# CoPE cross-attention: where two table products stand in TensorE's order, and which engine adds the curve's first value to the maximum

### Which function is being tuned?

```python
gates = sigmoid(attn_logits)
pos = flip(cumsum(flip(gates, -1), -1), -1)
pos = minimum(pos, npos_max - 1)                   # 64 positions
pos_ceil, pos_floor = ceil(pos), floor(pos)        # as integers
logits_int = einsum('bhqd,dn->bhqn', query, pos_emb)
w = pos - pos_floor
cope = take_along_axis(logits_int, pos_ceil) * w + take_along_axis(logits_int, pos_floor) * (1.0 - w)
scores = softmax(logits + cope(Q, logits, pos_emb), axis=-1)
out = einsum('bhqk,bhkd->bhqd', scores, V)
```

### What does the change do?

In slot 2 TensorE makes the first table product right after the logits, in slot 3 the second, also right after the logits; before, both stood in slot 3, ahead of the turned maximum and behind it. ScalarE copies them out in the same slots, and the waits that guard `gate_ps` follow the new order. VectorE no longer adds the curve's first value to the maximum; TensorE turns `start_at` and the maximum by two products that are summed in PSUM, the first of which does not wait for the maximum.

```diff
@@ -756,7 +756,7 @@
             sem(f"c_s{n}") for n in ("tablesb", "gate", "lift", "anchorsb", "over", "base", "exp", "norm"))
         s_edge, s_anchor, s_near, s_hot, s_muxed, s_start, s_prod, s_peak, s_rowmax, s_less, s_rden = (
             sem(f"c_s{n}") for n in ("edge", "anchor", "near", "hot", "muxed", "start", "prod", "peak", "rowmax", "less", "rden"))
-        s_chain, s_placed, s_add, s_held, s_top = (sem(f"c_s{n}") for n in ("chain", "placed", "add", "held", "top"))
+        s_chain, s_placed, s_add, s_held = (sem(f"c_s{n}") for n in ("chain", "placed", "add", "held"))
 
         block = open_block(nc, ctx, sems)
         quads_in_all = B * HEADS * 2
@@ -887,9 +887,10 @@
             def tables(i, n):
                 if n == 0:
                     pe.wait_ge(s_qka, 32 * (i + 1))
-                    after(pe, s_anchorsb, i)
+                    after(pe, s_gate, 8 * i)
                 else:
                     pe.wait_ge(s_tablesb, 2 * i + 1)
+                    after(pe, s_anchorsb, i)
                 nc.tensor.matmul(gate_ps[:, :], knots[:, 8 * n:8 * n + 8, :].rearrange("p m a -> p (m a)"), q_a[:, :],
                                  start=True, stop=True).then_inc(s_tableps, 1)
 
@@ -901,8 +902,10 @@
                 key = GATE_ORDER[n]
                 nc.tensor.matmul(gate_ps[:, :], k_a[:, key * 128:(key + 1) * 128], q_a[:, :], start=True, stop=True).then_inc(s_gateps, 1)
 
-            def places(i, s):
+            def places(i, s, kept=None):
                 pe.wait_ge(s_gate, 8 * i + 8)
+                if kept is not None:
+                    pe.wait_ge(s_tablesb, kept)
                 pe.wait_ge(s_chain, LINKS * (i + 1))
                 nc.tensor.matmul(gate_ps[:, :], before[:, :], place[s][:, 7, :], start=True, stop=False)
                 nc.tensor.matmul(gate_ps[:, :], upto[:, :], place[s][:, 4, :], start=False, stop=True).then_inc(s_placeps, 1)
@@ -949,9 +952,10 @@
                 mm.then_inc(s_scored, 1)
 
             def turn_peak(n, x):
+                after(pe, s_norm, n)
+                nc.tensor.matmul(soft_ps[:, 0:128], start_at[x][:, :], ident[:, :], start=True, stop=False)
                 pe.wait_ge(s_peak, n + 1)
-                after(pe, s_norm, n)
-                nc.tensor.matmul(soft_ps[:, 0:128], peak[x][:, :], ident[:, :], start=True, stop=True).then_inc(s_peakps, 1)
+                nc.tensor.matmul(soft_ps[:, 0:128], peak[x][:, :], ident[:, :], start=False, stop=True).then_inc(s_peakps, 1)
 
             def bases(n, x):
                 pe.wait_ge(s_rowmax, n + 1)
@@ -970,8 +974,8 @@
             def piece(i, t, at):
                 if t < 2 and at < 4 and not final(i):
                     gates(i + 1, 4 * t + at)
-                elif t == 3 and at in (1, 2) and not final(i, 2):
-                    tables(i + 2, at - 1)
+                elif t > 1 and at == 0 and not final(i, 2):
+                    tables(i + 2, t - 2)
 
             def step(i, s):
                 ahead = not final(i)
@@ -1002,7 +1006,7 @@
                         bases(n - 1, 1 - x)
                     piece(i, t, 3)
                     if t == 2 and ahead:
-                        places(i + 1, 1 - s)
+                        places(i + 1, 1 - s, None if final(i, 2) else 2 * i + 5)
 
                     def between():
                         if t == 2 and ahead:
@@ -1019,6 +1023,7 @@
                 gates(0, n)
             places(0, 0)
             turn_anchor(0)
+            pe.wait_ge(s_anchorsb, 1)
             for n in range(2):
                 tables(1, n)
             pick(0, 0, 0, lambda: None)
@@ -1085,8 +1090,8 @@
                     def aside(at):
                         if t < 2 and ahead:
                             gate(i + 1, 1 - s, 4 * t + at)
-                        elif t == 3 and at in (1, 2) and not final(i, 2):
-                            keep_table(i + 2, at - 1)
+                        elif t > 1 and at == 0 and not final(i, 2):
+                            keep_table(i + 2, t - 2)
 
                     aside(0)
                     if two:
@@ -1212,9 +1217,7 @@
 
             def top(n, x):
                 dve.wait_ge(s_scored, n + 1)
-                nc.vector.tensor_reduce(peak[x][:, :], score_ps[:, :, :].rearrange("p k q -> p q k"), AX.X, ALU.max).then_inc(s_top, 1)
-                dve.wait_ge(s_top, n + 1)
-                nc.vector.tensor_tensor(peak[x][:, :], peak[x][:, :], start_at[x][:, :], ALU.add).then_inc(s_peak, 1)
+                nc.vector.tensor_reduce(peak[x][:, :], score_ps[:, :, :].rearrange("p k q -> p q k"), AX.X, ALU.max).then_inc(s_peak, 1)
 
             def top_row(n, x):
                 dve.wait_ge(s_peakps, n + 1)
```

### What does the profiler show before the change?

One profiled execution on the slowest core, in us unless ns is written; L12 is line 12 of the kernel. 1 busy time (PEld: TensorE's weight loads), 2 busy tenths in 40 slices (PEclk: granted clock), 3 DMA queues, 4 the chain that ended last, 5 costly groups with the idle time before them and its releaser, 6 DMA issues. The chain is left out here.

```text
span 13689.2 us, 172386 instructions
## 1 busy us (share of the span) xinstructions
PE 11636.6 (85%) x54902; PEld 7795.5 (57%) x54902; DVE 7724.8 (56%) x14164; ACT 4384.1 (32%) x7378; POOL 6636.8 (48%) x5384
## 2 busy tenths in 40 slices
PE   8777899986688888888888888888888888888745
PEld 3555333334366666666666666666666666666521
DVE  0111444432266676667667766666667666666533
ACT  0011233321133333333333333333333333333210
POOL 0000000000077777777777777777777777777500
PEclk9789999987799999999999999999999999999866
DMA  3111222221111111111111111111111111111123
GB/s 76 47 46 43 74 76 76 76 65 61 58 38 40 42 42 38 39 42 41 40 38 41 42 42 37 40 42 41 40 38 42 41 41 37 40 42 41 36 70 104
DMA packets 1054791, 669.07 MB, mean 49 GB/s; under 512 B 804354, under 2 KB 846082, under 8 KB 1054738
## 3 DMA queue, kind: packets, MB, share of 16 engines
q1 hardware_dynamic: 981010, 659.99, 16.7%
q10 hardware_dynamic: 73728, 8.42, 0.4%
HBM read 482.28 MB, written 185.60 MB: 49 GB/s over the span
## 5 line engine op out<-in xcount | busy, mean ns | idle before, releaser
L1311 POOL TENSOR_TENSOR c_total<-c_total,c_over 128x384 f32<-128x384 f32 (+3 forms) x3584 | 3402.5, 949 | 400.0 <-DVE c_over L1211 123.0
L929 PE MATMUL c_pickps<-c_table,c_hot 128*128 128x112 f32 x16384 | 3311.4, 374 | 267.0 <-DVE c_hot L1180 258.8
L929 PEld LDWEIGHTS c_pickps<-c_table,c_hot 128*128 128x128 f32 x16384 | 3187.7, 223 | 529.8 <-issue 523.4
L1188 DVE COPY_PREDICATED c_pickps<-c_upper,c_pickps 128x256 f32<-128x256 uint32 (+1 forms) x1024 | 798.9, 826 | 2176.3 <-PE c_pickps L929 2176.3
L1278 POOL IOTA c_digitrow<- 1x128 f32 x1 | 0.3, 256 | 3678.7 <-POOLq L66 3678.7
L1311 POOL TENSOR_TENSOR c_total<-c_total,c_middle 128x1024 f32<-128x1024 f32 x512 | 1201.2, 2346 | 990.4 <-DVE c_middle L1202 990.2
L1062 ACT ACTIVATE c_over<-c_place,c_thresholds 128x384 f32<-128x384 f32 (+3 forms) x3584 | 1589.9, 526 | 0.0
L1211 DVE TENSOR_TENSOR c_over<-c_over,c_pickps 128x384 f32<-128x384 f32 (+3 forms) x3584 | 1437.2, 446 | 0.0
L1290 POOL TENSOR_TENSOR c_place<-c_place 128x512 f32<-128x512 f32 x768 | 977.2, 1272 | 774.5 <-ACT c_place L1050 733.0
L1299 POOL TENSOR_TENSOR c_place<-c_place 128x1024 f32<-128x1024 f32 (+1 forms) x512 | 1060.2, 2093 | 427.2 <-DVE c_place L1175 427.2
L947 PE MATMUL c_scoreps<-c_total,c_ident 128*128 128x512 f32 x2048 | 1237.1, 736 | 0.0
(11 more groups left out here) (210 smaller groups left out, 14100.7 us busy)
## 6 DMA issues: line engine op xcount, KB each, us to landing
c_digits<-t_digits SPq DMA_DIRECT2D x512, 256.0 KB
t_tables<-c_tablesb SPq DMA_DIRECT2D x256, 256.0 KB, 2.0
c_table<-t_tables SPq DMA_DIRECT2D x1024, 56.0 KB, 2.3
a_q<-t_qa SPq DMA_DIRECT2D x64, 512.0 KB
a_k<-t_ka SPq DMA_DIRECT2D x64, 512.0 KB
c_kb<-t_kb SPq DMA_DIRECT2D x256, 128.0 KB, 2.3
a_q<-t_qa SPq DMA_DIRECT2D x128, 128.0 KB, 2.4
a_k<-t_ka SPq DMA_DIRECT2D x128, 128.0 KB, 2.5
```

The source lines that it names most:

```text
L929: mm = nc.tensor.matmul(pick_ps[:, h // 4, 0:WIDTH, r * 8:(r + 1) * 8], hot[t % 2][:, h, :], table[s][:, :, :, t * 16 + h].rearrange("p l ...
L1188: ins = nc.vector.copy_predicated(pick_ps[:, :, at:at + width, :], far.unsqueeze(2).to_broadcast([128, 4, width, 32]), pick_ps[:, :, at + ...
L1311: nc.gpsimd.tensor_tensor(a, a, b, ALU.add).then_inc(s_add, 1)
```

### How long did it take before?

| quantity | value |
|---|---|
| time, median of three | 13640.67 us |
| profiled execution: time, span | 13691.15 us, 13689.2 us |
| busy share of the span: PE, PEld, DVE, ACT, POOL | 85%, 57%, 56%, 32%, 48% |
| 6000 to 8000 us, in the CoPE stage (about 28 groups): PE busy, mean granted clock | 1761.70 us, 0.91 |
| same stretch: DVE busy, POOL busy | 1399.00 us, 1448.13 us |
| same stretch, PE idle: for the maximum (L954) in 111 places, for the one-hot of the first slot (L929) in 28 | 140.8 us, 57.8 us |
| same stretch: addition of the first value (L1217), 112 times | 58.1 us, mean 519 ns |

### What happened to the run time?

The kernel now needs 3.1% less time.

The changed kernel takes 13204.28 us (four runs, 13195.99 to 13240.95), the kernel before 13641.18 us beside it: a ratio of 0.9687, with a 95% interval of 0.9662 to 0.9711. That is 437 us, or 437 / 128 = 3.41 us for each group of the CoPE stage.

What follows compares the result with a forecast made beforehand. TensorE was taken to set the CoPE stage's pace, except where it waits for VectorE in slots 2 and 3. 0.55 + 1.5 + 0.6 = 2.65 us a group, times 128, 340 us, gave 13300 us, range 13100 to 13620.

Steps and rivals of the forecast that it cites:

- Slots 0 and 1, 0.3 us each from the missing addition: In slots 0 and 1, the addition leaving VectorE was expected to gain about 0.3 us each.
- Slot 2: In slot 2, table product (1.02 us) and missing addition cancel to about zero; less idling may keep `places` fast: 0.6 us.
- Slot 3: In slot 3, table product costs 1.0 us, missing addition gives 0.7, `add_cope` gains 1.56; net 1.3 to 1.5 us.
- A product between logits and values keeps the clock up: In slot 3, a table product after the logits was to keep the full clock, gaining `add_cope` 1.56 us.
- The other side, 13705 us: Clock stays low, slot 3 loses 0.4 us, slot 0 slows too: 0.5 us net a group; slower by over 0.3%: 0.11.

### Why was the prediction right in its time and wrong in its reasons?

The prediction said 13300 us, and the kernel takes 13204 us. The direction and the rough size were right. In part that is luck: of a group's gain (2.65 us forecast, 3.42 us measured) slot 2 gave 1.3 us more than forecast and slot 3 0.6 us less, and the credit went to the wrong half of the change.

A group has four slots of TensorE's work, and there are 128 groups. In a slot come logits, the product with the values, `add_cope` (the products that add the position term to the logits), the turn of the maximum that VectorE finds, and the pick for the next slot; in slot 2 also `places`, two products for the next group's positions. Times of slots and of products are means over 6000 to 8000 us, worked out from PE's timeline.

**The main cause of the gain is that the addition left VectorE's chain between the maximum and its turn.** Moved alone, it made the kernel 417 us faster (ratio 0.9691, 0.9666 to 0.9716); the whole change gave 437 us (0.9687, 0.9662 to 0.9711). The table products' move alone gave 197 us. On top of the addition's move it adds 29 us (13233 to 13204 us), and the two intervals overlap; the addition's move on top of it adds 249 us (13454 to 13204 us).

It is mainly the shorter chain and not TensorE's additional product: with the addition left out of the kernel altogether the time fell by 333 us (in slot 2 the maximum was turned 1.42 us after `add_cope`, 2.19 us before, and `places` was slow in 12 of 29 groups, before in 28 of 28), and with the additional product put in while the addition stayed on VectorE it did not change (1.0012, 0.9993 to 1.0032). In that last kernel TensorE's wait for the maximum in slot 2 fell from 2.19 to 1.62 us, but the maximum came no sooner after `add_cope` (2.23 us against 2.19), and `places` behind it stayed slow in 28 of 28 groups: filling the wait did not help, ending it sooner did. The shorter chain and the product together gave 84 us more than the shorter chain alone; the intervals (0.9708 to 0.9794 and 0.9666 to 0.9716) just overlap, so whether the product earns something once the chain is short stays open.

Point by point:

- *Slots 0 and 1, 0.3 us each from the missing addition:* right, 16.62 to 16.30 and 16.59 to 16.27 us, in every run without the addition on VectorE and in none with it.
- *Slot 2: the new table product (1.02 us) pushes `add_cope` back and the missing addition gives that back, about zero; `places` at the full clock in part of the groups gives 0.6 us:* this is the step that failed. Slot 2 gave 1.91 us. The table product was paid for by the clock and not by the missing addition: `add_cope` ended only 0.12 us later in the slot, since the product with the values (1.87 us, 2.18 before) and `add_cope` itself (1.96 us, 2.50 before) ran faster. So the shorter chain was left as gain: the maximum was turned 1.32 us after `add_cope` where it had been 2.19 us, and the two halves of `places` took 2.23 us where they had taken 3.45 us, the first half being slow in 5 of 29 groups, before in 28 of 28. With the addition moved alone slot 2 fell by 1.43 us: the maximum was turned 1.45 us after `add_cope`, and `places` took 2.36 us, slow in 9 of 29. The shorter chain paid twice: by itself, and by the clock of what stands behind it.
- *Slot 3: the table product delays VectorE's chain by 1.0 us, the missing addition gives 0.7, `add_cope` gains 1.56 by the clock, net 1.3 to 1.5:* the mechanism held and the net was too large. These terms add up to 1.26 us, and the sum used 1.5. `add_cope` went from slow in 22 of 28 slots to slow in none (3.19 to 1.96 us), and with the table product ahead of it it ended 0.44 us sooner; from there to VectorE's one-hot, which the next pick waits for, it took 0.91 us less. Two things that the sum left out took some back: the one-hot took 0.16 us longer, and the pick behind it, at the low clock, 0.33 us longer. The slot gained 0.87 us. With the addition moved alone, and `add_cope` still slow in 15 of 29, it gained 1.03 us.
- *A product between logits and values keeps the clock up:* right, and shown by itself. With two products a group that nobody reads, put in that place in the kernel before, `add_cope` took 1.96 us in every slot of the stretch, and the kernel was 277 us faster (VectorE's addition was short throughout there too, 0.29 us, so not all of that need be the clock's). With the table products one place later, behind the values, the kernel took 13339 us, 134 us more than the changed kernel, and the table product itself took 1.4 us on average instead of 1.13.
- *The other side, 13705 us, by a clock that stays low and falls for longer once slot 3 has no fillers:* it did not come. The clock does fall at the end of slot 3, but the low stretch lies on the pick of the next slot 0, 7.02 us where it had been 6.69; slots 0 and 1 themselves got shorter.

The two halves are worth 417 and 197 us alone, 614 us by addition, and 437 us together. They do not add up because both shorten the same stretch. From `add_cope` to the turned maximum, slot 2 took 2.19 us before, 1.64 us with the tables moved alone (VectorE's addition then took 0.29 us where it had averaged 0.68), 1.45 us with the addition moved alone and 1.32 us with both, and `places` was slow in 28 of 28, 15, 9 and 5 of 29 groups. Once the addition was gone, the tables' move took another 0.48 us off slot 2 and put 0.16 us on slot 3, where the table product now stands ahead of `add_cope`.

### What carries over to other kernels?

When an engine idles on a short chain in another engine, the instruction to look at is the small one between the two: VectorE's addition took 0.52 us a slot on average, 2.1 us a group, and leaving it out was worth 2.75 us a group here, since with it TensorE's clock also fell on `places`, behind the wait, in more groups (28 of 28 against 12 of 29). Where two parts of a change mend the same wait, time each alone before crediting either; the part that the prediction was built on was worth 197 us alone and 29 us beside the other. A product's place within a slot is worth checking by the granted clock of the stretch behind it, since the same work one place later cost 134 us.

### What did the runs show of the hardware?

The granted clock fell to the 1.2 GHz level with no idle time in TensorE's row. Windows of the kernel before (stretch and length, busy time and instructions of PE, PEld, DVE, ACT and POOL, granted clock, DMA share and GB/s): PE is busy for 2.00 of 2.00 us in each window from 7037 us on, with picks, logits, values and at last `add_cope`, and the clock goes from 1.00 to 0.50. A product put behind the logits prevented it: with two such products a group that nobody reads, `add_cope` took 1.96 us in all 57 slots 2 and 3 of 6000 to 8000 us, where it had been above 2.1 us in 31 of 56.

```profile
7037.00:7039.00 2.00, 2.00 (x12) 2.00 (x11) 0.00 (x0) 2.00 (x6) 2.00 (x1) 1.00 0.21 33
7039.00:7041.00 2.00, 2.00 (x23) 1.60 (x22) 1.21 (x2) 1.27 (x4) 1.84 (x2) 1.00 0.13 16
7041.00:7043.00 2.00, 2.00 (x16) 2.00 (x16) 1.97 (x4) 0.00 (x0) 0.00 (x0) 0.83 0.49 180
7043.00:7045.00 2.00, 2.00 (x3) 0.74 (x3) 1.79 (x6) 0.29 (x1) 0.72 (x1) 0.50 0.17 66
```

The Trainium skill, "TensorE: Matmul & The Clock Gate", section "What's actually happening", says that the gate is set by how busy the engine has been recently. By that, and by the busy time of the profile's rows, the first three of these windows should have been followed by the full clock, and `add_cope` should have taken 1.96 us. The measured 0.50 and 3.52 us behind them decide: a row that the profile counts as busy is not enough to tell that the clock will stay.

VectorE's one-hot comparison took longer in the kernels without VectorE's addition: its median over 6000 to 8000 us is 1278 ns in the kernel before and in the three runs with the addition on VectorE, and 1383 to 1487 ns in the four kernels without it. In slot 3 TensorE waits for it, and there it took 1.53 us on average after the change and 1.37 us before.

The same addition of 128x128 values on VectorE took 0.29 us in slots 0 and 1 of the kernel before and up to 1.07 us in slots 2 and 3; with a table product, or one that nobody reads, behind the logits it took 0.29 us in all 115 cases. Why either changed was not tried.
